# Where the table-lookup steps sit among the 40 periods of an attention pass: from spread evenly to two per period in two stretches

### What is the reference?

```python
# attention: B=4, S=1024, D=256, H=16 heads of 16
qkv = x @ w_qkv + b_qkv                       # x is layernormed
q = _rmsnorm(q, q_ln_w); k = _rmsnorm(k, k_ln_w)
scores = einsum('bhqd,bhkd->bhqk', q, k) * scale, causal mask
x = x + softmax(scores) @ v -> out @ w_out + b_out
# FFN
def _ghost_linear(x, idx, lut):
    w = lut[idx]                              # 688 x 256 indices, 16 table values
    return jnp.einsum('bsh,oh->bso', x, w)
h = silu(_ghost_linear(x, gate_idx, lut)) * _ghost_linear(x, up_idx, lut)
x = x + _ghost_linear(h, down_idx, lut)
```

### Which lines change?

The 48 steps per pass stay, their order and their code too; only `lut_steps` differs. Before, every period had one step, and those with `p % 10` equal to 3 or 8 had two. After, periods 5 to 22 and 36 to 39 have two, periods 2, 3, 4 and 23 one, and periods 0, 1 and 24 to 35 none (`FIRST_X` is 4, `RT` 8, `NP` 40, `NPER` 10).

```diff
     def lut_steps(p):
 
-        return 2 if p % NPER in (3, NPER - 2) else 1
+        if FIRST_X < p <= FIRST_X + 2 * RT + 2 or p >= NP - 4:
+            return 2
+        return 1 if p in (2, 3, FIRST_X, FIRST_X + 2 * RT + 3) else 0
 
     assert sum(lut_steps(p) for p in range(NP)) == NLUT * LUTB
```

### What does the profiler show before the change?

One profiled execution on the slowest core, in us unless ns is written; L12 is line 12 of the kernel. 1 busy time (PEld: TensorE's weight loads), 2 busy tenths in 40 slices (PEclk: granted clock), 3 DMA queues, 4 the chain that ended last, 5 costly groups with the idle time before them and its releaser, 6 DMA issues.

```text
span 934.5 us, 20405 instructions
## 1 busy us (share of the span) xinstructions
PE 762.4 (82%) x7366; PEld 478.7 (51%) x7366; DVE 732.2 (78%) x2227; ACT 534.4 (57%) x1070; POOL 244.2 (26%) x237
## 2 busy tenths in 40 slices
PE   0744788887888888896888889888877999999998
PEld 0531344443454443354454435543344887878887
DVE  8538798999988989995888989689942766666665
ACT  1550277787776878864687777588995212122111
POOL 6120044445334445441444443100000000000000
PEclk9965599999999999997999989899998999999999
DMA  5022300012230012213000221300002011111100
GB/s 193 23 85 85 80 2 25 25 48 87 74 108 8 24 41 64 82 49 109 8 24 24 73 78 58 108 8 2 3 24 68 1 46 45 45 45 45 46 23 23
DMA packets 53006, 46.96 MB, mean 50 GB/s; under 512 B 7494, under 2 KB 46249, under 8 KB 52908
## 3 DMA queue, kind: packets, MB, share of 16 engines
q1 hardware_dynamic: 51196, 43.57, 15.5%
q10 hardware_dynamic: 1712, 2.11, 0.7%
HBM read 28.61 MB, written 16.78 MB: 49 GB/s over the span
## 4 chain that ended last, share of the span: by engine, by line
DVE 42%; PE 37%; ACT 12%; issue 5%; PEld 2%; ACTq 1%; POOL 1%; DVEq 0%; PEldq 0%; POOLq 0%
DVE maxj L867 12%; DVE mfull L871 10%; PE sc L1379 8%; ACT probs L730 7%; PE ov L1331 6%; PE mx L1142 5%; DVE picked L1049 4%; PE sc L1194 3%; PE mx L1397 3%; PE mx L1167 3%; PE mx L1379 2%; PE sc L1189 2%; DVE parts L852 2%; DVE xnT L1082 1%; PEld mx L1397 1%
## 5 line engine op out<-in xcount | busy, mean ns | idle before, releaser
L730 ACT ACTIVATE probs<-sc,escale 128x512 f32<-128x512 f32 (+1 forms) x640 | 378.8, 648 | 82.4 <-PE sc L1194 66.7
L593 POOL TENSOR_TENSOR wlook<-wlook,picked 128x484 f32 (+1 forms) x144 | 177.6, 1240 | 268.8 <-DVE picked L1049 268.3
L867 DVE CUSTOM_DVE_ANT_0 maxj<-mx,causal 128x128 bf16<-128x128 f32 (+3 forms) x512 | 219.3, 486 | 27.0 <-PE mx L1167 17.8
L871 DVE TENSOR_REDUCE mfull<-mx 128x1 f32<-128x512 f32 x256 | 162.7, 683 | 40.1 <-PE mx L1167 39.7
L1331 PE MATMUL ov<-probs,vaug 128*32 128x256 f32 (+1 forms) x2560 | 163.8, 375 | 0.0
L1167 PE MATMUL mx<-ks,qs 48*128 48x512 f16 (+3 forms) x768 | 119.2, 347 | 44.2 <-DVE mfull L871 22.3
L1194 PE MATMUL sc<-qs,ks 50*128 50x256 f16 (+1 forms) x1280 | 121.0, 268 | 28.4 <-ACT probs L730 27.4
L1331 PEld LDWEIGHTS ov<-probs,vaug 128*32 128x32 f32 x2560 | 68.2, 111 | 71.5 <-issue 44.3
L555 POOL TENSOR_TENSOR rstd<-var,minus_half 128x4 f32<-128x4 f32 (+1 forms) x12 | 16.4, 1370 | 319.0 <-DVE var L809 319.0
L754 ACT ACTIVATE probs<-sc 128x512 f32<-128x512 f32 x40 | 23.9, 598 | 124.5 <-PE sc L1379 90.5
L1194 PEld LDWEIGHTS sc<-qs,ks 50*128 50x128 f16 x1280 | 48.2, 96 | 86.0 <-ACT probs L730 65.1
(11 more groups left out here) (144 smaller groups left out, 1369.2 us busy)
## 6 DMA issues: line engine op xcount, KB each, us to landing
parts_scratch<-parts SPq DMA_DIRECT2D x16, 512.0 KB, 3.2
qs<-parts_scratch SPq DMA_DIRECT2D x96, 64.0 KB, 2.3
ks<-parts_scratch SPq DMA_DIRECT2D x96, 64.0 KB, 2.3
xin<-in_L_attn_x_dram SPq DMA_DIRECT2D x4, 1024.0 KB, 7.3
xres<-in_L_attn_x_dram SPq DMA_DIRECT2D x32, 128.0 KB, 2.2
x_scratch<-x2t SPq DMA_DIRECT2D x32, 128.0 KB, 1.7
xin<-x_scratch SPq DMA_DIRECT2D x8, 512.0 KB, 3.9
out_dram<-x2t SPq DMA_DIRECT2D x32, 128.0 KB, 1.7
```

Of the source, the lines that this page charges most:

```text
L593: nc.gpsimd.tensor_tensor(w, w, picked[:, step % 2, 0:LW], ALU.add).then_inc(picked_free, 1)
L730: nc.scalar.activation(probs[:, u % NPROBS, par * HP:(par + 1) * HP, 0:w], sc_bank(u, par)[:, :, 0:w], ACT.Exp, scale=escale[:, 0:1]).then ...
L867: last = nc.vector.tensor_tensor_reduce(out=maxj[:, k, col:col + w], in0=src, in1=causal[:, BANK - w:], scale=1.0, scalar=LEAST, op0=ALU.a ...
L871: last = nc.vector.reduce_max(mfull[:, at], src, AX_X)
```

### What were the times without the change?

| | |
|---|---|
| median of 3 runs | 933.7 us (932.12 to 935.85) |
| profiled execution | 936.46 us, span 934.5 us |
| PE busy | 762.4 us, 82% |
| DVE busy | 732.2 us, 78% |
| ACT busy | 534.4 us, 57% |
| POOL busy | 244.2 us, 26% |
| chain of waits, by engine | DVE 42%, PE 37%, ACT 12%, issue 5% |
| `picked` (L1049, DVE) | 144 times, 65.1 us, mean 466 ns |
| `wlook` (L593, POOL) | 144 times, mean 1240 ns |

### What happened to the run time?

Change in run time: +1.9%.

The changed kernel takes 949.87 us (median of 4 runs, 947.23 to 953.17) against 932.91 us for the kernel before (median of 4, 927.62 to 935.85): ratio 1.019, 95% interval 1.0131 to 1.0249. It is slower by 1.9%, where 928.2 us was forecast. The two profiled executions, which all rows here show, differ by less than the medians do: 12.0 us in their spans (946.5 and 934.5 us).

A forecast was written before the change was run, and what follows sets the result against it. VectorE was taken to bound the kernel where lookup steps leave; 3.3 us gained less 1.5 and 0.2 lost was put at -1.6 to -1.9 us in each of three passes, about -5.5 in all: 928.2 us, range 922.5 to 933.5.

The forecast's parts named there:

- VectorE as the limit where steps leave: Between 360 and 408 us VectorE was said to bound the kernel, busy for 47.34 of 48 us.
- 3.3 us per pass: Periods 27 to 36, going from 12 steps to 2: 3.3 us gained of 3.9, as TensorE soon becomes the limit.
- Ten periods of the last pass: Gauge for the gain: without lookup, ten periods take 28.35 us against 32.2, though they also hold output projection.
- 1.5 and 0.2 lost: Losses per pass: 1.5 us in the 43.3 us part (periods 7 to 16), 0.2 us for the other two parts.
- the 5.5 it used: Total gain over three passes, from a net of -1.6 to -1.9 us in each: about -5.5 us.
- half of 3.1 us: Periods 7 to 16, going from 12 steps to 20: 3.1 us added, VectorE's idle time taking about half.
- 0.2 us for the rest: Periods 17 to 26 and 37 to 6, each going from 12 steps to 13: 0.2 us lost together.
- a slower outcome of 945 us: VectorE waits for a `picked` buffer in most of 18 double periods, 0.3 us each, plus added work; slower had chance 0.10.

### Why was the prediction wrong: the cost was averaged over ten periods, and it lies in three?

**Main cause.** A pass over one batch element has 40 periods, and a lookup step is one `picked` operation on VectorE and one addition on GpSimd. The change puts two steps at the end of periods behind which VectorE's next operation (`mfull`, a reduction) frees the PSUM bank that TensorE waits for. There the delay is paid in full, GpSimd's longer run of additions holds up one more VectorE operation (`mrow`, on 32 columns), and TensorE, left idle, drops to its lower clock for the matmuls that everything behind waits for. Moving only four steps per pass into periods 5, 6, 15 and 16 of the kernel before made it 0.8% slower (938.89 us, ratio 1.0079, 1.0052 to 1.0106). The full change is slower by 1.9% (949.87 against 932.91 us).

**VectorE as the limit where steps leave: right, but the gain was sized too large.** The forecast took 3.3 us per pass for ten steps out of periods 27 to 36, 9.9 in all. These periods went from 32.2 to 30.1 and 30.2 us in the first two passes, 1.9 to 2.1 per pass. With the 14 steps of periods 24 to 35 left out and not made up, the kernel took 922.65 us, 7.7 less than before. Ten periods of the last pass, with 28.35 us, were no measure of the gain: they are its periods 7 to 16, without output projection. The forecast's own terms (3.3 gained, 1.5 and 0.2 lost) also add up to 1.6 us per pass and 4.8 in all, not to the 5.5 it used.

**The step that failed: what the added steps cost.** The forecast split the pass into parts of ten periods, took half of 3.1 us as lost in periods 7 to 16 because VectorE had idle time, and 0.2 us for the rest, where the count of steps hardly changed. Measured, periods 7 to 16 grew by 3.5, 2.2 and 3.6 us in the three passes, and periods 17 to 26, with one step more, by 2.0, 4.1 and 3.9: 19.3 us in all, where the forecast had 5 for everything that gets steps. The count was the wrong measure: 17 to 22 got 12 steps for 7, and 24 to 26 gave up their three. In the length of single periods most double ones cost nothing, so VectorE's idle time did hide the work there. Period 7 cost 5.7 us over the three passes, 17 with 18 8.0, 23 to 25 5.1, and all other periods from 8 to 22 4.6. The periods that lost steps gave back about 7.

**How one 0.38 us step becomes 2.4 us.** In period 7 of the second pass the clock did not fall, and it grew by 1.03 us: 0.38 for the second `picked` and 0.64 for `mrow`, which went from 0.19 to 0.83 us under GpSimd's additions. In the other two passes the clock fell as well, and it grew by 2.3 and 2.4. With useless transposes given to TensorE in the gaps of periods 7 and 17, VectorE as late as ever, the clock stayed up and these two places lost 7.4 us, not 13.7. So 6.3 us of the loss is the lower clock in those two places, and it was no part of the forecast. Periods 23 to 25 grew by 0.7 us in the pass in which the clock did not fall in them and by 2.3 and 2.2 in the two in which it did: some 3 us more, by comparison of passes alone.

**GpSimd: the right suspicion, the wrong mechanism.** The forecast named a slower outcome of 945 us, by VectorE waiting for a free `picked` buffer, as GpSimd's additions come late. The trace shows no wait of VectorE for these additions. Those of a period with two steps run for 2.5 us on end instead of 1.2, and so they reach into `mrow`, one of the operations that read two tensors of SBUF; in the kernel before GpSimd was done 0.5 us ahead of it in those periods. With GpSimd's additions narrowed from 484 to 4 columns (the table sum is then incomplete) `mrow` took 0.19 us everywhere and the ratio was 1.0104 (1.0059 to 1.0149), not 1.019. The Trainium skill, "SBUF — State Buffer", section "SBUF: two separate sides", says that VectorE and GpSimd share one pair of ports by an exclusive lock, and that a VectorE operation with two SBUF inputs is among those that need it. The trace agrees: `mrow` takes 0.83 to 0.87 us at the six places where two additions run, and ends within 0.05 us of theirs at 346.4 us. It was not alone: ahead of period 23 a `picked`, which reads a single large tensor of SBUF, took 0.76 us instead of 0.47 in each pass, and none did with the narrow additions.

**The clock.** In the 4 us up to the QK matmuls of period 17 TensorE was busy for 1.31 us, then the granted clock stood at 0.50, 1.2 GHz; with useless transposes in the gap it was busy for 2.16 us there and in the kernel before for 2.47, and the clock stayed at 1.00. The Trainium skill, "TensorE: Matmul & The Clock Gate", section "What's actually happening", says that the clock is set by how busy the engine has been of late. These three measurements agree with it.

**What stays open.** The same place in the same kernel falls in one pass and not in the next (period 7: two of three). With one of two steps taken out ahead of all three places (seven steps per pass moved to later periods) the kernel was level with the one before (ratio 1.0015, 0.998 to 1.005); in its profiled execution the clock fell in periods 11, 17 and 28 of one pass at 1.2 to 1.3 us each, where it did not before. How much of that belongs to the periods that still have two steps and how much to chance was not separated. The lengths of periods are those of two profiled executions, 12.0 us apart; the medians are 17.0 us apart. The other three runs of the changed kernel had a lower mean granted clock (0.924 to 0.931) than the profiled one (0.935), which points the same way, but they were not traced.

### What carries over to other kernels?

Filler work does not cost by the engine's free time in a stretch; it costs where the next operation of its engine releases another engine. Before filler is moved, mark those places (here: the reduction that frees a bank for a long row of matmuls) and keep it out of the period ahead of them; most other periods took it free. A delay of TensorE that is short for itself is to be charged with the lower clock as well, and a longer run of GpSimd work with whatever VectorE operation on SBUF lies under it, even a tiny one.

### What did the runs show of the hardware?

- An operation of VectorE on 32 columns with two SBUF inputs took 0.83 to 0.87 us, not 0.19, when GpSimd was adding two SBUF tensors. The reductions out of PSUM beside the same additions kept their time (0.684 us on average after, 0.683 before). A `picked` operation (484 columns of a single SBUF tensor) took 0.76 us instead of 0.47 when it started under an addition, and an `xn` operation of 256 columns 0.66 instead of 0.41.
- Behind a wait of TensorE that grew from 1.0 to 1.7 us the clock went from 1.00 to 0.50, from 349.8 to 353.2 us. Not every time: in period 7 it fell in two passes of three, and with only four steps per pass moved it fell in period 17 in one of three, though `mrow` was held in all.
- With 0.9 us of useless transposes in that gap the clock stayed at full in all six places, and periods 17 and 18 took 1.0 to 1.4 us less than without them.
